# The state-space scan of a four-layer kernel: factors and states in two PSUM banks, their sum on GpSimd instead of TensorE, and a new order

### Which function is being tuned?

```python
def _selective_scan(x, A, Wb, bb, Wc, bc, Wdt, bdt):      # N = 16 states
    dt = jax.nn.softplus(x @ Wdt + bdt)
    Bm = x @ Wb + bb
    Cm = x @ Wc + bc
    dA = jnp.exp(dt[..., None] * A)
    dBx = dt[..., None] * Bm[:, :, None, :] * x[..., None]
    def step(h, ins):
        dA_t, dBx_t, C_t = ins
        h = dA_t * h + dBx_t
        y = jnp.einsum('bdn,bn->bd', h, C_t)
        return (h, y)
    ...
x_ssm = _selective_scan(x, A, Wb, bb, Wc, bc, Wdt, bdt)
z = jax.nn.silu(u @ Wg + bg)
return x_ssm * z @ Wout + bout
x = x + _L0_attn_ref(_layernorm(x), ...)
x = x + _L0_ffn_ref(_layernorm(x), ...)
x = x + _L1_attn_ref(_layernorm(x), ...)                  # the layer above
x = x + _L1_ffn_ref(_layernorm(x), ...)
```

### Which lines change?

The sums over states leave TensorE. GpSimd adds the products of states 1 to 15 to `y`, an SBUF tile into which VectorE writes the product of state 0. The ring of three tiles for the decay factors goes: ScalarE writes a state's factors over two neighbouring PSUM banks (the two in which TensorE had summed), VectorE scans in place there, and the product with the row of C reads the banks and writes the ring tile that had held the input term. So the factors of a state wait for the product of the state before. VectorE's gate reads `y` from SBUF in one instruction instead of two. Softplus gets a tile of its own, and ORDER is another list of the same steps, without the 8 sums of state 0.

```diff
-            "y": [("c_sum", b, n) for b in range(B) for n in range(NS)],
+            "y": [("c_sum", b, n) for b in range(B) for n in range(1, NS)],
...
+            def add_state(b, n):
+                wt.wait_ge(c_prod.sem, c_prod.at(b, n + 1))
+                if n > 1:
+                    wt.wait_ge(c_sum.sem, c_sum.at(b, n - 1))
+                pool.tensor_tensor(y, y, hb[:, n % RR, :], ALU.add).then_inc(c_sum.sem, 1)
...
-            def c_sum(b, n):
-                wt.wait_ge(c_prod.sem, c_prod.at(b, n + 1))
-                for h in range(NH):
-                    if n == 0:
-                        U.wait_bank_free(wt, f"C{b}.y{h}")
-                    last = pe.matmul(bank[C_BANKS[h]][:], ident[:], half(hb[:, n % RR, :], h), start=(n == 0),
-                                     stop=(n == NS - 1))
-                    if n == NS - 1:
-                        filled(f"C{b}.y{h}", last)
-                if n < NS - 1:
-                    filled(f"C{b}.m{n}", last)
...
             def decay(b, n):
                 if n == 0:
                     wt.wait_ge(dt_done.sem, dt_done.at(b, 1))
-                if n >= RDA:
-                    wt.wait_ge(c_scan.sem, c_scan.at(b, n - RDA + 1))
-                if n == 2:
-                    wt.wait_ge(c_bcd, 16 * (b + 1))
-                act.activation(dA[:, n % RDA, :], dt, ACT.Exp, scale=A_sb[:, n:n + 1]).then_inc(c_dA.sem, 1)
+                    for h in range(NH):
+                        U.wait_empty(wt, f"C{b}.bc{h}")
+                else:
+                    wt.wait_ge(c_prod.sem, c_prod.at(b, n))
+                act.activation(h_bank, dt, ACT.Exp, scale=A_sb[:, n:n + 1]).then_inc(c_dA.sem, 1)
...
-                dve.tensor_tensor(hb[:, n % RR, :], hb[:, n % RR, :], Cb[:, g % RB, :], ALU.mult).then_inc(c_prod.sem, 1)
+                dst = hb[:, n % RR, :] if n else y
+                dve.tensor_tensor(dst, h_bank, Cb[:, g % RB, :], ALU.mult).then_inc(c_prod.sem, 1)
...
-                if n >= RR:
-                    U.wait_filled(wt, f"C{b}.m{n - RR}")
+                if n > RR:
+                    wt.wait_ge(c_sum.sem, c_sum.at(b, n - RR))
+                elif n == RR:
+                    wt.wait_ge(c_scan.sem, c_scan.at(b, 1))
                 dve.tensor_tensor(hb[:, n % RR, :], Bb[:, g % RB, :], w, ALU.mult).then_inc(c_dBx.sem, 1)
...
-                dve.tensor_tensor_scan(hb[:, n % RR, :], dA[:, n % RDA, :], hb[:, n % RR, :], 0.0, ALU.mult,
-                                       ALU.add).then_inc(c_scan.sem, 1)
+                dve.tensor_tensor_scan(h_bank, h_bank, hb[:, n % RR, :], 0.0, ALU.mult, ALU.add).then_inc(c_scan.sem, 1)
...
-                for h in range(NH):
-                    read(f"C{b}.y{h}", dve.tensor_tensor(half(w, h), psum(f"C{b}.y{h}"), half(z, h), ALU.mult))
+                wt.wait_ge(c_sum.sem, c_sum.at(b, NS - 1))
+                dve.tensor_tensor(w, y, z, ALU.mult).then_inc(c_yz.sem, 1)
```

More of the change, by code:

```diff
@@ L75 @@
 ORDER = (
[L76 to L115, removed]
@@ L116 @@
-    "KRTOUOUSSKNTONUONSOSGGGGGGGGSSSGGGGGGGGG"
+    "AAAAAAAWAWAAAAAAAAAAAAWWWAAosAoAsoqAsowqqAoAsosswwAoAqqwosqAwwossAoAqqowsswAoqAqsoqwwsAoAqqoAPsswwowqqsqwwww"
+    "wPPPPPAPPPPPPPAPPPAAPAAWWPPPPWWWWWWAAAAAAAAAAAKRKRRRRRoATosAUqoTUUUTKssqUUANoUUNTsKKUqAwwwUUKTUTOURUSoOUqKRN"
+    "ANToAUUOsKUUNwqOoAssoUTNUUSSOAKUORRTsoUNSAKUUNoUTOAqqURRNwsosOTUKUAowNSSSSKUTOUUOUqqARUKssNTSUoRRKKUOTUANUOU"
+    "TNUUwSoSOqUSSUNUOANsOwwoAAAqsqswqowwwsqqqwSwSGwwwGGPPGGGGPPPGPPPPPAPAPCCPPCCPPPPPPAAAAAAAAAAAAACoCCCKCACCCCC"
@@ new lines @@
+    "CCCCCsCRdTRbbUTRxRRRKKUUUcThUcbbUpUUxdThNpKUKxKUTNccdUOhRUUbbOpoTUxUdhTpKURccNUxUdyNKKhUTOpUUxdNhccbbbpUUUyy"
+    "yydxScRSOOSNSShpdxhNRTOpKxORdRUThNKUUTUUccbbRKyUUpxKTUbbUyydNxhUpUTOxbcUdNhUSOpSSURRUOdNATyNThOKPKpxcdcUhUNy"
+    "UOSUbpOyyxSSSxUUdNNhpOcdchOySopbSSyxdhpssGqyCCCCCqAGGGPPPPPoAoAsPPPPGwGGPPGPUUCCUqNCPCCoCCssCCCCwwqAoqCCCCCC"
+    "CwwbqsAboAqsCqoUxxPcccdbxNbhpdsxhwwAobbcApPPxqPPPdPPhpRRRRRoywAwdsThqpKbbKKodcccOhspUNNAdxoqTThRAssOUowNpqTU"
+    "KUbTNAOdOKKKyyxxwowsAcKhqoNNTRspwqsOqdqUUOhRTRRywwwwwUpNyyTTPPKSyUSNKKKKUKccxdPPPPAhPPPPAOAPARAAbPbOPASSANSS"
@@ new lines @@
+    "pPANTOTOdxNhRpAcURRUOAATNTxUbcUdhNTRKSPPPATOpxOSAbNbdAAAPOocSUUPSPcNNyySShpONORKdAsToAxxURRRThRpyKKObUUUTUUd"
+    "sNUKKTbyhpUNUccORdoxUTNSSRhAyyUUOTpUyUOKUSSxUoUdNKKAOhpTURNRRUOUyTqUUNRCCssGUCCqKUTSCKKSPUUoGGPOUTNTPPPsUwUA"
+    "PPPKNRqUGPOoSSSUPUNTPPwOUUwRROAPoNUGGGSOTUNKqASsSKKqqOUTUNoGsGAUROoTUUUNASSOUSssNPoUUONOAwwwqwoUUUsANNoqqqAS"
+    "SSPKPPPPPPRRRRRTsUOwqToNKwwUNTssAUOwoNqTANOoAKsowqKKKKUwUOTGqssqGqGNGRGGGGGRRUCTNOTUKKORRUCCTwwwwwPPPCCCCCCP"
+    "PCCCPPSPNCCPOPPTSSCCKKCKCPNPPPROSUNUOTNTbPbbSRCxNUUdTccSORKcKKxhOpNTASRPRdPUUhbNOOSpTNTUUSbSNdxScxPPxOOybbhN"
@@ new lines @@
+    "NRRpdTyhpKcdRcUhOKTRKRUUUUSSTUpTUOxUUxKdNhpUTOUUSdNyAyyAAcbbcxRhNpdhAOcSAATpxbKKdhUUANUUcpyyRRKbUKTxxUUcdSAc"
+    "AbbhpOUASANdhpAbOASxAROATdUGGchNAKcUTOUUpRNTRoUGGUdUNyAKSxUROUKKSGRGbUTNUOhTGGGyUyUyOUpTKRxbUUdNSoRSSUhTUSpN"
+    "UKxOUOUdNhUNTKcOsUOpSUSUNqcdGANxsoOOAhypyyyoCCCCSSSSACGGGGssPoAPPPPGGGGPPPPPPPUqUCoCCPwwUCCCCsCCqqqACCCCCCoP"
+    "CPPAPsCCwwsoqqAsbcccowwswqqPCPPdxhpdbbxxbhApoNNxdhPAopAsdhcopKKKRNcsAOdsobxwyUATKRRKKyThopNUUqObbbqAxsRwwdhq"
+    "oTcNNTpUUOwAdqsyOsoxRRqTSSwwNNsbqqOUhOwwwwwcccRpTKbPPNxUTUPAdhPPPNPPpORRPNKPOAAPyyTTAPRKKSAdRUUOSKATNATOUUxx"
@@ new lines @@
+    "SKSNKhKKNRONOSTpORTUURRdNTAbAATSOUNUcSANSOANPPPPPPSKPPRRhpyyyAAAxdAAOOobTcRUAbShTbysxoUUpKxxcRKRTKccUUUdNUyS"
+    "SOThpUAUdbNUKsSoTOhpcKUAURdGKoyGyUhNTcbSUUpOxUURRRUdshNNpxyyKOdTNUhOpATSoUUOyCKTUUUGGCSKUqqRCRCUCTPNUUTAOwPK"
+    "sKPPPoUUPPPNUUPSPPPAORTRwSSSSUNRUNPOKGGUURTNGUOqsUUGGTKKNTUUOUUNqqoSSSwwOUUwPOPSssUNUOPPPPPPANSoSARoUORANqqN"
+    "SsUOwwKossNqqKTNTAURoRROUNwTNAsTOoKKGsUAoqUNAoqssRwKwSROqSRTAwwNoqTqKKsUOqAwTOowwSsqUUKRRwwKKNwNTGGGGOOTPUGK"
+    "KGGGRPPCNCCTOPPPSPPUUPPCNCCPPCNCKOTCCSSCRRTNSSUCUPPOCRKKRCCCCCCNbbbTOdOcTSSxxUNUOPSbPPPPPbNTNhccpUOdNOxxOhRT"
@@ new lines @@
+    "KpSdhRKUUTpURUxdUccRRRTKhpUTUNybASSSycybdUUhKpcNUUbKxTOUdKUhpxTORSUUdhAANUTpxbKOURUcbdhNbcycypxAdhUUxARANKTS"
+    "yUpAAUOUAcbUdxNATAcAhOpdKANhAKKpAAAyxOdcUURTNRbSRUhOSSUTSSRUUGNKyUUOTpUxoOUdbbTUKKNshGGUGARNUUGGRpObGGyyTUOx"
+    "TUUccdhNUKGopSNUOUUyxxSyyOdAhSNSScpOoNdOhqwpyAysCSCCCCsSSoPsAqGGGGoPPGGPPPAqqsGGPPoPPPPUUCCAswwoCPCAoCCCCCCC"
+    "UCsAqwCCCCCCqqowwAbbbsscoNNqqsACOdcKoxhpcdxbxhbPPPPPPcPPUbpAsxodRhTAopwdwqqhNURRRKpNxRdOKKcshAKTNsTUyyUpwwwd"
+    "ToccbOxxbhAspRUbboqdAqwyywqhoKyKKKNSpTcsysNTqqOwOxdUUhNwwwRRwpPNOxTTOccUSNUdPPAhAyKPPPRPPKPpORPRNAScTSSNAAPP"
@@ new lines @@
+    "AOdOxKcRRTUhKAASUpTSSAbNRAAKKTNdOyxUUObPAAPPPPbSSNTPPPhRTpOUNUSxcdRRANTAAAOoUONNOhKsAxORKTTpoyUUUUdsUThccRbb"
+    "ARUoNKKpRTUUUdANSyyoxUhSSSUTApxObKUKUdKxchNpqOORURTdNhUpTUwUUyyyyRNsCUUOCUoCCTSAKSsCNUOPKUToUGUAPRPPPqqqswNo"
+    "SPPSPUOUPAPPPNwTwKKOUUKNPRRSUOTSOUTsGRRGsGGGSSUUqNKUOTRUUPPPPKKPPPPNUTUOUNTSSSUUOoUUGANwOUUNoUqOsUNwOsSSSARq"
+    "qUNowASNosAoKKRUOqwNNTsswRKqTGAoUUqqONAGNswGTOoswAOowRRqqsUTKSSAwoKsGKqqRGNwOGTwwwRURRUwKSNTPNOTUOTUNKGGGGKP"
+    "PTCCPPPPPUUSSPCOPNNKKKKCCORPPPPPPCCCCSPPPPOTCCNRRTCSUROTKKUCCUTNRRCNTCCOUUSSCCbNOdOTbxcbbNcchOpUNxxdhRRNpRTT"
@@ new lines @@
+    "KdbhUKKUUpTxUUUccSdOhpUUNSSUKKdxhbbRRpONKyyyyxdTcSShpTccOOdURxNhSURUpcbbbROTUUUUxxUydTKbbhpNUUOxdhGSGGSSyGNN"
+    "pRRKcTccyOdGGUhUpOTUUxxUdRhbpSSNKRGGyyKUTOUUdhKpNKURSSUTOUdRNUUxTGcNKyUOTUbhOUURNKKyUTOpUxUdhNUbbSUSSNTUccyO"
+    "UOpUUdNxNOhpxSSydcOhSSSpyyGGGGCCCCCPPPPPPPPPPGGGGPCCCCCCCCCCCCCCCCCPPCCbdbbcccxhPPPpxdhpdbxchpdbPPPPbcyxKKhp"
+    "dxyyhbpxdchpbbccxdhpdcKKxyhpxdcbhpyyyyxbdhpUcxbbUdhKpdccyxPhpdxybbyhpURNxxTdhNccpUbURORRdxyRNNhpTTdOhUcpTKKK"
+    "UNyyyNTUUONORRRTSCCUCKKCOTCNNTOORRPPPPPPPPUURPPSSNNKKKTTOOPPPSSSUUNTORUNRTKNKTOSUNONUSORRPSPPPOSTNTUNUOSSNSP"
@@ L117 @@
+    "PPPOOKKSSUUUNNKKRRRRUROKNNTTUOUNTNTRKKKOUOTRUNNSSTOUROUTNKKTOUNRORUNTSNSOUKORRSTNTUOSUKGGGGGGRTNOSTKURSNSROU"
+    "KKSTNNTOUOSUGNNOGGSSSOSGGGGGGGGG"
 )
@@ L132, in build @@
     XS = 5
-    RDA, RR, RB = 3, 4, 3
+    RR, RB = 4, 3
     RS_A, RQ = 3, 3
@@ L168, in dram @@
             return nc.dram_tensor(name, shape, dt, kind="Internal").ap()
-        bank = [ctx.enter_context(nc.psum_tensor(f"bank{i}", [P, HW], F32)) for i in range(8)]
         UP_BANKS, OUT_BANK, TURN_BANK = (0, 1), 2, 3
         C_BANKS, A_BANKS = (4, 5), (6, 7)
+        bank_pair = ctx.enter_context(nc.psum_tensor("bank_pair", [P, T], F32))
+        bank = {i: ctx.enter_context(nc.psum_tensor(f"bank{i}", [P, HW], F32)) for i in (0, 1, 2, 3, 6, 7)}
+        for i, n in enumerate(C_BANKS):
+            bank[n] = bank_pair[:, i * HW:(i + 1) * HW]
         Wk, Wq = sb("Wk", [P, D]), sb("Wq", [P, D])
@@ L241, in build @@
         carry = sb("carry", [P, EF])
[L243 to L247, removed]
+        arena_c = sb("arena_c", [P, (RR + 2 * RB + 5) * T])
+        h_bank = bank_pair[:, :]
+        hb = arena_c[:, 0:RR * T].rearrange("p (r n) -> p r n", n=T)
+        at = RR * T
         Bb = arena_c[:, at:at + RB * T].rearrange("p (r n) -> p r n", n=T)
@@ L251, in build @@
```

(33 more changed lines are left out.)

### Where does the old version spend its time?

How to read it: one execution, slowest core, us unless ns; L and a number is a source line. 1 busy time by engine, 2 the same in 40 slices (tenths; PEclk the granted TensorE clock), 3 DMA queues, 4 the chain that set the end, 5 groups by cost and what they waited for, 6 DMA issues and landing times.

```text
span 2252.4 us, 27136 instructions
## 1 busy us (share of the span) xinstructions
PE 1658.0 (74%) x7776; PEld 992.6 (44%) x7776; DVE 1474.5 (65%) x2782; ACT 1187.4 (53%) x2256; POOL 921.4 (41%) x599
## 2 busy tenths in 40 slices
PE   4659748876789868696879869876789768656771
PEld 1337325633456535453446536434456546322441
DVE  4755578557776578567867677766786546768510
ACT  2235445537554675347645576446654576255451
POOL 0130620251565338274544435262207743533164
PEclk9769779987899879797899879977999789868696
DMA  9554166334754376454854387425754568536363
GB/s 240 82 166 139 24 227 221 99 84 156 245 160 133 80 258 197 117 135 149 261 141 129 83 256 224 135 66 154 241 162 124 119 183 266 154 123 216 88 145 70
DMA packets 329790, 352.09 MB, mean 156 GB/s; under 512 B 34697, under 2 KB 276393, under 8 KB 329385
## 3 DMA queue, kind: packets, MB, share of 16 engines
q1 hardware_dynamic: 284584, 316.64, 46.5%
q0 software_dynamic: 45056, 33.72, 8.4%
HBM read 284.65 MB, written 67.04 MB: 156 GB/s over the span
## 4 chain that ended last, share of the span: by engine, by line
PE 29%; issue 11%; ACT 9%; DMA 8%; POOL 8%; DVE 3%; SPq 2%; POOLq 0%; ACTq 0%; DVEq 0%
PE bank L906 5%; POOL x L742 5%; PE bank L840 4%; PE bank L764 3%; PE bank L814 3%; PE bank L766 3%; PE bank L765 3%; ACT yrow L1139 2%; PE bank L915 2%; DMA mix<-weights 2%; POOL rows_B L725 1%; DMA x<-outs,slot_idx 1%; ACT xn L992 1%; PE bank L867 1%; DMA arena_c<-bc_rows 1%
## 5 line engine op out<-in xcount | busy, mean ns | idle before, releaser
L742 POOL DMA_INDIRECT x<-outs,slot_idx x256 | 513.3, 2005 | 349.4 <-DMA outs<-yrow 221.7
L906 PE MATMUL bank<-mix 128*128 128x256 f32 (+1 forms) x960 | 281.5, 418 | 71.7 <-ACT yrow L1139 34.7
L840 PE MATMUL bank<-arena_c,ident 128*128 128x512 f32 x512 | 277.7, 685 | 76.3 <-DVE arena_c L1324 76.3
L764 PE MATMUL bank<-xT_ring,mix 128*128 128x256 f16 (+1 forms) x960 | 278.2, 290 | 49.7 <-DMA mix<-weights 13.2
L1338 DVE TENSOR_TENSOR_SCAN arena_c<-arena_c 128x1024 f32<-128x1024 f32 x128 | 288.3, 2276 | 3.9 <-ACT arena_c L1081 3.7
L766 PE MATMUL bank<-xT_ring,mix 128*128 128x256 f16 (+1 forms) x960 | 276.4, 288 | 0.0
L765 PE MATMUL bank<-xT_ring,mix 128*128 128x256 f16 (+1 forms) x960 | 276.4, 288 | 0.0
L906 PEld LDWEIGHTS bank<-mix 128*128 128x128 f32 (+1 forms) x960 | 177.1, 203 | 134.7 <-issue 58.1
L1450 DVE SCALAR_TENSOR_TENSOR mix<-bank,winv,mix 128x256 f32<-128x256 f32 (+1 forms) x240 | 113.8, 479 | 181.1 <-ACT mix L1122 163.8
L1139 ACT ACTIVATE yrow<-bank,xg 128x128 f32<-128x128 f32 x480 | 149.6, 364 | 114.6 <-PE bank L915 86.4
L1131 ACT COPY y_ring<-bank 128x256 f32<-128x256 f32 x240 | 89.1, 371 | 200.6 <-PE bank L906 200.2
(11 more groups left out here) (209 smaller groups left out, 3020.4 us busy)
## 6 DMA issues: line engine op xcount, KB each, us to landing
arena_c<-bc_rows SPq DMA_DIRECT2D x256, 512.0 KB, 6.4
mix<-weights_B SPq DMA_DIRECT2D x120, 352.0 KB, 3.1
outs<-yrow SPq DMA_DIRECT2D x240, 128.0 KB, 3.2
mix<-weights SPq DMA_DIRECT2D x120, 192.0 KB, 3.6
xg<-rows_B SPq DMA_DIRECT2D x120, 129.0 KB, 3.9
xg<-rows_D SPq DMA_DIRECT2D x120, 129.0 KB, 2.5
mix<-weights_D SPq DMA_DIRECT2D x120, 128.0 KB, 2.1
mix<-in_W SPq DMA_DIRECT2D x120, 64.0 KB, 1.9
```

Of the source, the lines that this page charges most:

```text
L742: pool.indirect_dma_start(out=x[:, b % XS, j, :], out_offset=None, in_=y_d[q], in_offset=bass.IndirectOffsetOnAxis(ap=slot_idx[:, q % RJ, ...
L764: pe.matmul(o, hi, xh, start=True, stop=False)
L840: last = pe.matmul(bank[C_BANKS[h]][:], ident[:], half(hb[:, n % RR, :], h), start=(n == 0), stop=(n == NS - 1))
L906: last = pe.matmul(o, w2(s, k)[0:rows, c, :], h_ring[n % RH][0:rows, c * NB:(c + 1) * NB], start=(c == 0), stop=(c == NC[s] - 1))
```

### How long did it take before?

| | kernel before |
|---|---|
| median of runs | 2248.88 us |
| profiled execution, its own time | 2254.19 us |
| its span | 2252.4 us |
| TensorE busy | 1658.0 us (74%) |
| VectorE busy | 1474.5 us (65%) |
| ScalarE busy | 1187.4 us (53%) |
| GpSimd busy | 921.4 us (41%) |
| mean granted clock of TensorE | 0.85 |

### What did the forecast say?

TensorE, busiest at 1658 of 2252 us, was taken as the bound, with VectorE busiest afterwards. 140 us gained less 40 lost gives 100: about 2150 us, 8 in 10 between 2040 and 2270.

### Faster or slower?

Slower: a run takes 1.1% more time than it did.

The kernel after took 2273.01 us (median of ten runs, 2260.84 to 2281.68) beside 2245.12 us for the kernel before in the same runs: a ratio of 1.0114, with a 95% interval of 1.009 to 1.0138. That is slower by 1.1%, where 4% faster had been forecast; the time lies 3 us above the forecast's range of 2040 to 2270 us.

The account below looks back on a forecast made before the run.

Parts of the forecast that it names:

- an addition of 2.4 us fits under VectorE's 4.7 us: In the scan, GpSimd's estimated 2.4 us addition per state fits within VectorE's 4.7 us of steps for that state.
- the forecast's 1200 us: GpSimd's total busy time with 290 us of additions, some 1200 us, still below TensorE's 1380 and VectorE's 1475.
- The relief of TensorE: Taking the sum over states and its waits for products off TensorE was to gain about 140 us gross.
- the sum's share of the chain of waits: TensorE's sum over states held 4% of the span on the chain of waits, about 90 us of gain.
- The loop through the one pair of banks: Factors, scan and product of a state run one after the other: 0.3 us lost per state, 40 us over 128.
- The rival for slower: ScalarE and GpSimd reach the serial loop 1.5 us late per state, 192 us, giving about 2300 us; slower: chance 0.19.

### Why was the prediction wrong?

**Outcome and main cause.** The kernel became 1.1% slower (1.0114 of the time before, 1.009 to 1.0138) because GpSimd's 120 additions hold up VectorE. With the additions left out and all else of the change kept, the kernel took 0.9808 of the time before; with them 1.0114. That is 3.1% of 2245 us, about 69 us. By these ratios the change without its additions would have been 43 us faster; with them it is 26 us slower.

**How the additions cost.** They cost by their length beside VectorE. Cut to 8 of 1024 columns, with the same places and waits in GpSimd's list, they left the kernel at 0.9851 (0.9797 to 0.9905), 13 us above the kernel without them. At full size, an instruction of VectorE that reads two SBUF tiles and starts while an addition runs does nearly all of its work after the addition: 33 of the 128 input terms (VectorE's first step of each state) ended 1.08 to 1.16 us behind an addition that they had started in, and the mean of all rose from 1217 to 1567 ns, 45 us in all. Attention's products and scans and some smaller steps rose too, so that VectorE was busy 1563.3 us instead of the 1478.2 us with additions of 8 columns: 85 us more for the same work. The scan and the product with C, which read one operand from PSUM, kept their lengths (2276 to 2291 ns, 1212 to 1218 ns). That it is VectorE's lost time that costs, and not GpSimd's own, shows with the factors in SBUF and the input term always right behind a product: 78 of 128 input terms ran into an addition, the mean of all was 2413 ns, and the kernel took 2354.64 us, against 2196.89 us without additions. There the additions took 295.5 us on GpSimd instead of 327.2, but cost VectorE 177 us instead of 86, and the kernel some 147 us instead of 69. With the additions put into the kernel before, where scan and product also read SBUF twice, the scan went from 2276 to 2593 ns and the kernel took 2531.97 us, 261 us more than with no sum in that order. VectorE was busy only 135 us more (1469.6 to 1604.9); in that order it also waited 131 us for additions to end, where in the new order it waited 13 us.

The Trainium skill, in "SBUF — State Buffer", section "Who interferes with whom", says that a VectorE instruction with two SBUF inputs contends with a GpSimd instruction that reads SBUF. The same page of the Trainium skill, section "Summary: rules for kernel authors", says that of such a pair the one that issues second is blocked until the first has finished. This trace agrees: the held input terms end 1.08 us behind the addition, and the scan and the product, with one input in PSUM, are not held. The Trainium skill's "GPSIMD Engine Reference", section 4.1, puts GpSimd at about half of VectorE's speed for elementwise steps of two inputs; undisturbed additions took 2.35 us here, against 1.22 us for VectorE's step of this shape.

**The step that failed first: "an addition of 2.4 us fits under VectorE's 4.7 us".** The length was right (2.35 us undisturbed, 2.73 us in the mean), and GpSimd's total stayed below the forecast's 1200 us (1110.6), but the two engines were taken as independent. The price of the additions stood as zero in the sum; it was about 69 us.

**The relief of TensorE: 140 us forecast, not there by itself.** The forecast took the sum's share of the chain of waits, 90 us, and two thirds of TensorE's 76 us of waiting for products. With the sum simply left out of the kernel before, and nothing put in its place, the time was 1.0123 of before (1.0077 to 1.0169): slower. TensorE's granted clock fell from 0.850 to 0.787, and its other work took 1484 us instead of 1380, so 104 of the 277.7 us came back. With idle products put in at the places of the sum, for no one and without waits, the clock was 0.856 in the profiled execution (0.840 to 0.856 over ten), that work took 1374 us, and the time was 1.0059 (1.003 to 1.0087). So some 255 us of TensorE's work were free in that order, and taking away its waits for products gained nothing either. The clock that this work held goes with 110 us of TensorE's other work; that this is why it was free is likely, but not shown apart from all else. Why the kernel without the sum is slower than before, and not just as fast, is not shown beyond that. In the new order the relief counts for more: the kernel before in the new order took 1.0346 of the time before, the change without additions 0.9808, 121 us less; but 78 of these 121 us only pay back what the new order costs the old mechanism. The step that failed is to read a share of the chain of waits, and an engine's busy time, as time that leaves the span with them.

**The loop through the one pair of banks: 40 us forecast, none measured.** The forecast charged 0.3 us a state because ScalarE's factors wait for VectorE's product of the state before. Without additions, the kernel with this loop and the kernel with two tiles of factors in SBUF instead took 0.9808 and 0.9809 of the time before. VectorE's waits for factors fell from 56.5 to 2.5 us between the two, and the time stayed. This is so in an order that is laid out for the loop: with the whole change in the old order, the steps moved only as far as they must, VectorE waited 200.8 us for factors and the kernel took 2582.37 us. That is 50 us more than with the sum alone moved to GpSimd in that order, and how much of it is the loop's is not shown.

**The order: not in the sum at all.** The forecast treated the new list as neutral. By itself it costs the old mechanism 3.5%, and the change in the old list costs 15% (the additions alone in that list 12.7%). Order and mechanism belong together, and none of the prices above is shown outside the order in which it was measured.

**The rival for slower: engines that come late to the loop, 1.5 us a state, 2300 us.** Its side of the result was right and its cause was not. VectorE waited 43.6 us for factors and 13 us for additions to end, 0.4 us a state and not 1.5. GpSimd's waits in front of additions, 421.2 us, did not matter: with additions of 8 columns it waited 586.2 us there, and the kernel was 1.5% faster than before.

### What carries over to other kernels?

Before moving elementwise work to an engine that looks idle, list what runs beside it and where each operand lies: here nearly all of VectorE's input terms, with two SBUF operands, that started inside a GpSimd addition were held until it ended (33 of 37, and 78 of 78 with the factors in SBUF), and the scan and the product, with one operand in PSUM, were not. A single SBUF operand is no safeguard, as the second point below shows. Time an engine's relief by leaving its work out altogether, with nothing in its place, before trusting its share of the chain of waits; here that run was 1.2% slower. Where a list fixes the order on every engine, price a mechanism and its order together.

### What did the runs show of the hardware that was not expected?

- An input term that writes PSUM but reads two SBUF tiles is held just as one that writes SBUF: all 78 that started inside an addition ended about 1.09 us behind it.
- Steps that read a single SBUF tile can be held too. Six of attention's steps that scale or clip a 128x512 tile in place (lines 1254 and 1258 of the kernel after) started inside an addition; all six ended 0.28 to 0.29 us behind it, and five of them took 2.57 us, where the same steps undisturbed took 0.41 to 0.66 us.
- GpSimd is held too: of 33 additions that started during an input term 31 took 3.1 us or more, most of them about 3.25 us, instead of 2.35 us.
- Work on TensorE can cost nothing and come with a higher granted clock: in the same stretch of the first scan (298 to 390 us) the clock was 0.67 without the sum, 0.82 with it, and 0.80 with idle products in its place.
- The new order makes ScalarE load its tables 186 times instead of 127, at 1.28 us each, 76 us more of ScalarE's time. No run parts what that costs the kernel.
